# A graph kernel on Trainium2: running edge counts made by TensorE instead of scans on VectorE, in a new order of work

## The chip, the cores and the metric

The kernel runs on all 8 cores of one Trainium2 chip. Each core takes 2 of the 16 batch elements, and the cores share nothing but the inputs. The metric is the device time of the slowest core in microseconds (us). Engines: PE is TensorE, DVE VectorE, ACT ScalarE, POOL GpSimd, SP the engine that issues most DMAs.

## What is computed

Four graph layers with residuals, each behind a layer norm and a relu, on x of 16 x 512 x 128 with one adjacency matrix of 512 x 512 (about 0.4% of its entries and the diagonal are edges):

```python
h = relu(layernorm(x)); x = x + L0(h, adj, ...)   # graph attention, then a GIN sum and an MLP
h = relu(layernorm(x)); x = x + L1(h, adj, W, e, bias)
h = relu(layernorm(x)); x = x + L2(h, adj, ...)   # Chebyshev: L and 2 L L - 1
h = relu(layernorm(x)); x = x + L3(h, adj, ...)   # attention over index pairs
```

The change concerns L1, whose attention matrix is built from the number that each edge has in row-major order:

```python
m = adj > 0
idx = cumsum(m.reshape(-1)) - 1
vals = e[0][idx].reshape(adj.shape)      # e has 128 entries, a later index takes the last
A = softmax(where(m, vals, NEG), axis=1)
out = (A * eye) @ (h @ W[0]) + (A * (1 - eye)) @ (h @ W[1]) + bias
```

## The kernel before

All data stay in SBUF. A matrix of 512 x 512 is held as T = 4 tiles of 128 rows; x and its layers as 4 tiles of 128 nodes for each of the 2 batch elements (a number behind a step's name, as in weigh.1, is the batch element). adj_n is the adjacency by rows, adj_t its transpose. Matrices that need precision are split in two f16 parts (high and low).

Each engine has a list of steps in ORDER, written out by hand, and runs it strictly in that order; semaphores join the engines. SP issues x, adj_n, the biases, the vectors, adj_t and last the weights, and ACT issues the columns and the first three weight matrices.

Beside the batch chain there is a preparation chain for the matrices, woven into the same lists. The steps that matter here:

- DVE edges (L588) makes edge = adj_n > 0 in f16. DVE count (L593) runs four scans, one for each tile, which give the running number of edges in a row; its last column is the row's count. DVE number (L612) multiplies them with edge, so that a place without an edge holds 0.
- PE edge_starts (L1058 to L1074) counts the edges of each column, in two halves, with one-column matmuls (L1065), and then, from the row counts, the edges ahead of each row (L1072, L1073) into the bank prep0. DVE row_starts, row_counts, row_ends, pick, pick_ends and late_0 to late_4 work on these columns of 128x4. DVE degrees refines the root of the degrees for POOL's deg_diag.
- PE picked (L1082, L1085) gathers rows of number into prep1; one_hot compares them. edge_args (L651), edge_max (L656), edge_exp (ACT), edge_scale and edge_low make the softmax weights. late_edges (L645) and late_diag (L738, two operations) serve rows whose edges come after the 128th.
- PE att_0 to att_3 build the transposed attention in prep0 and prep1, and ACT's att steps (L422) read them out; DVE att_own takes the diagonal, PE own_spread spreads it.
- PE d_spread, ACT deg_row (L439), POOL lap0 and lap1 (L339) and lap_eye (L344), ACT lap_high (L442), POOL lap_low make the Laplacian. POOL runs its list in order too: deg_diag stands ahead of gin_low0 (L320).

The batch chain: x_turn (PE, then ACT), project, score_cols and score_rows on PE; ACT gat_mask (L391, from edge); DVE scores (L836, reads a bank and gat_mask); ACT scores (L481) and exp (L487); PE weigh (transposes, L1182), DVE weigh (L853), PE heads (L1189); DVE heads_stats to heads_shift, with ACT heads_root between; ACT gat_out (L491, L492), POOL gat_low, PE gin, ACT gin, PE mlp_in; DVE mlp_stats, mlp_join, f_root (L788, L791, L794) and mlp_shift (L805), with ACT f_root between; ACT mlp_apply, PE mlp_turn, ACT mlp_turn, PE mlp_out. Each later layer is the same in kind: DVE stats, join, root (the same three lines), shift, apply (DVE half, ACT half), ACT high, DVE low, then matmuls over nodes (off, lap) and by weights (l1_base, l1_out, u, l2_base, l2_out), with ACT's off (L508) copying the sum. m_root, n_root and p_root belong to L1, L2 and L3.

PE starts with warm_up(11) and then, as its first step, warm_up(6): matmuls of 512 columns whose result isn't used (L1027).

## Time and profile before

| what | value |
|---|---|
| median of 2 runs | 114.37 us (113.7 and 115.04) |
| the profiled execution, its time | 113.28 us |
| its span on the slowest core (core 2) | 111.6 us |
| spans of the 8 cores | 110.8 to 111.6 us |
| mean granted TensorE clock by core | 0.951 to 0.969 |

The span runs from the first to the last instruction of a core; the execution's time also holds what lies around it. The clock is a share of TensorE's full 2.4 GHz. A start in a timeline is us from the span's start; a group such as x4 is one row, with the time from the start of its first to the end of its last instruction. Neighbouring instructions of one engine overlap by some 0.1 us at their ends. A bracket at a row's end is the idle time of the engine before it and what ended it.

### The profile page before, as it was taken

The page shows a single profiled execution, that of the slowest core. Times are in us where ns is not written, and L with a number is a line of the kernel's source. Part 1 is how long each engine was busy: PE and PEld are TensorE (multiplying, and loading weights), DVE is VectorE, ACT ScalarE, POOL GpSimd, SP SyncE. Part 2 cuts the span into 40 slices and gives each one's busy share as a digit, 9 for nine tenths or more (in the row PEclk, how much of TensorE's full clock was granted, in tenths as well). Part 3 has the DMA queues.
Part 4 walks back from the last instruction along what each step waited for, and adds up shares of the span by engine and source line. Part 5 has one row for each costly group of instructions (what it writes and reads, how often), then busy time and mean ns, then how long its engine had stood idle before and what let it go on. Part 6 is the DMA issues. An engine that isn't in the chain of part 4 may idle for free.

```text
span 111.6 us, 2101 instructions; the slowest of 8 cores (110.8 to 111.6 us)
## 1 busy us (share of the span) xinstructions
PE 93.6 (84%) x697; PEld 70.6 (63%) x697; DVE 84.8 (76%) x350; ACT 68.6 (61%) x165; POOL 25.5 (23%) x32
## 2 busy tenths in 40 slices
PE   4963899988979678897887888999999987993980
PEld 1332887956969425474645456677987975893970
DVE  0159999899799999997985966956562487969761
ACT  3016899999996438486779693463543236478320
POOL 7400005278021030409960029400000000000000
PEclk9999555699999999999999999999999999999999
DMA  0999910000000000000000000000000000000005
GB/s 23 223 285 371 342 51 0 9 0 0 3 0 0 0 0 3 0 6 0 0 0 0 6 0 0 0 0 0 6 0 0 0 3 6 3 0 0 0 0 188
DMA packets 1460, 4.26 MB, mean 38 GB/s; under 512 B 293, under 2 KB 554, under 8 KB 1194
## 3 DMA queue, kind: packets, MB, share of 16 engines
q1 hardware_dynamic: 1162, 3.94, 10.5%
q10 hardware_dynamic: 288, 0.20, 1.2%
q8 instruction: 5, 0.08, 0.3%
q14 instruction: 5, 0.04, 0.1%
HBM read 3.61 MB, written 0.52 MB: 37 GB/s over the span
## 4 chain that ended last, share of the span: by engine, by line
DVE 39%; PE 38%; ACT 11%; DMA 6%; issue 4%; SPq 0%; DVEq 0%; ACTq 0%
PE bank L1131 8%; DMA x_all<-x 6%; DVE s_t L836 4%; PE bank L1295 4%; PE bank L1189 3%; PE bank L1146 3%; PE bank L1164 3%; DVE g_pt L853 2%; PE bank L1137 2%; PE bank L1141 2%; PE bank L1138 2%; DVE f_rstd L805 2%; DVE g_y L877 2%; DVE s_t L892 2%; PE bank L1270 2%
## 5 line engine op out<-in xcount | busy, mean ns | idle before, releaser
L1131 PE MATMUL bank<-w,s_e 128*128 128x128 f32 x80 | 10.7, 279 | 0.4 <-ACT s_e L500 0.4
L1131 PEld LDWEIGHTS bank<-w,s_e 128*128 128x128 f32 x80 | 9.9, 191 | 1.0 <-ACT s_e L500 0.6
L1189 PE MATMUL bank<-s_h,g_pt 128*128 128x128 f32 x64 | 7.7, 278 | 0.0
L1189 PEld LDWEIGHTS bank<-s_h,g_pt 128*128 128x128 f32 x64 | 7.3, 192 | 0.2
L349 POOL TENSOR_TENSOR lap_t<-lap_f,lap_t 128x1024 f16<-128x1024 f32 x2 | 4.7, 2352 | 8.5 <-ACT lap_t L442 8.5
L1027 PE MATMUL bank<-ones 128*128 128x512 f16 x17 | 5.2, 475 | 1.6 <-POOL eps_col L288 1.6
L1182 PE MATMUL bank<-ident,s_e 128*128 128x128 f32 x32 | 4.7, 279 | 1.6 <-DVE g_pt L853 1.0
L339 POOL TENSOR_TENSOR lap_f<-lap_s,deg_row 128x1024 f32<-128x1024 f32 x2 | 4.8, 2417 | 3.8 <-ACT deg_row L439 3.8
L487 ACT ACTIVATE s_e<-s_e,s_s 128x512 f32<-128x512 f32 x8 | 5.7, 713 | 0.0
L774 DVE BATCH_NORM_STATS2 s_stats<-x_all 128x6 f32<-128x128 f32 x8 | 1.7, 280 | 5.1 <-DMA x_all<-x 5.1
L1295 PE MATMUL bank<-s_e,s_t 128*128 128x128 f32 x32 | 4.0, 280 | 1.7 <-DVE s_e L1005 1.7
L481 ACT ACTIVATE s_e<-s_t,s_s 128x512 f32<-128x512 f32 x8 | 5.1, 711 | 0.0
L320 POOL TENSOR_TENSOR gin_t<-adj_t,gin_t 128x1024 f16<-128x1024 f32 x2 | 4.4, 2232 | 2.9 <-ACT gin_t L400 2.9
L836 DVE CUSTOM_DVE_ANT_0 s_t<-bank,gat_mask 128x512 f32<-128x512 f32 x8 | 5.0, 687 | 0.0
L1182 PEld LDWEIGHTS bank<-ident,s_e 128*128 128x128 f32 x32 | 3.4, 141 | 2.5 <-ACT s_e L487 2.0
L1124 PE MATMUL bank<-bias_hl,bias_pick 128*128 128x512 f16 x10 | 4.2, 425 | 0.9 <-ACT s_e L495 0.9
L1295 PEld LDWEIGHTS bank<-s_e,s_t 128*128 128x128 f32 x32 | 3.7, 192 | 2.0 <-issue 2.0
L853 DVE TENSOR_TENSOR g_pt<-bank,adj_t 128x512 f32<-128x512 f32 x8 | 4.9, 678 | 0.0
L1027 PEld LDWEIGHTS bank<-ones 128*128 128x128 f16 x17 | 1.9, 119 | 4.4 <-issue 1.8
L362 POOL TENSOR_TENSOR s_e<-g_hg,s_e 128x512 f16<-128x512 f32 x2 | 2.3, 1158 | 10.5 <-ACT g_hg L492 10.5
L945 DVE TENSOR_TENSOR s_e<-bank,s_e 128x512 f16<-128x512 f32 x2 | 1.4, 690 | 4.4 <-ACT s_e L521 4.4
L593 DVE TENSOR_TENSOR_SCAN count<-edge 128x512 f16<-128x512 f16 x4 | 4.6, 1204 | 0.0
(296 smaller groups left out, 281.1 us busy)
## 6 DMA issues: line engine op xcount, KB each, us to landing
adj_n<-adj_rows SPq DMA_DIRECT2D x1, 1024.0 KB, 9.0
adj_t<-adj_cols SPq DMA_DIRECT2D x1, 1024.0 KB, 10.8
w<-weights SPq DMA_DIRECT2D x1, 576.0 KB, 11.6
x_all<-x SPq DMA_DIRECT2D x2, 256.0 KB, 5.2
out<-x_all SPq DMA_DIRECT2D x2, 256.0 KB, 2.0
w<-weights ACTq DMA_DIRECT2D x1, 192.0 KB, 6.4
rows<-vectors SPq DMA_DIRECT2D x1, 192.0 KB, 8.5
cols<-columns ACTq DMA_DIRECT2D x1, 4.0 KB, 4.4
```

The lines of the kernel that those rows point to most:

```text
L339: pool.tensor_tensor(lap_f[:, h], lap_s[:, h], deg_row[:].unsqueeze(1).broadcast_to([P, TH, N]), ALU.mult).then_inc(S["lap_made"], 1)
L349: pool.tensor_tensor(lap_t[:, 1, h], lap_f[:, h], lap_t[:, 0, h], ALU.subtract).then_inc(S["lap_low"], 1)
L481: act.activation(s_e[:, q, t], s_t[:, q, t], ACT.Prelu, bias=s_s[:, q, 0, t:t + 1], alpha=0.2).then_inc(S["s_lrelu"], 1)
L487: act.activation(s_e[:, q, t], s_e[:, q, t], ACT.Exp, bias=s_s[:, q, 4, t:t + 1], accum_out=s_s[:, q, 5, t:t + 1]).then_inc(S["s_exp"], 1)
L593: ins = dve.tensor_tensor_scan(count[:, t], edge[:, t], edge[:, t], 0.0, ALU.add, ALU.max)
L836: dve.tensor_tensor_reduce(out=s_t[:, q, t], in0=bank_b[q][:], in1=gat_mask[:, t], scale=1.0, scalar=FLOAT_MIN, op0=ALU.add, op1=ALU.max, ...
L853: dve.tensor_tensor(g_pt[:, q, :, t * P:(t + 1) * P], tiled(weigh_bank[q][t][:]), adj_t[:, :, t * P:(t + 1) * P], ALU.mult).then_inc(S["g_ ...
L1027: pe.matmul(prep0[:], ones16[:], ones16[:].unsqueeze(1).broadcast_to([P, T, P]), start=True, stop=True)
L1131: ins = pe.matmul(b[:, c], f[:, c], m, start=(first and t == 0), stop=(last and t == T - 1))
L1182: ins = pe.transpose(weigh_bank[q][t][:, j * P:(j + 1) * P], s_e[:, q, t, j * P:(j + 1) * P], ident[:])
L1189: ins = pe.matmul(bank_a[q][:, t * P:(t + 1) * P], g_pt[:, q, j, t * P:(t + 1) * P], s_h1[:, q, j], start=(j == 0), stop=(j == T - 1))
L1295: pe.matmul(bank_b[q][:, c], p_e[:, q, j, c], p_g[:, q, j], start=False, stop=False)
```

## The change

The four scans and the multiplication on DVE are gone. DVE makes a second edge matrix, edge_t, from adj_t (edges_t). PE makes the row counts from it with 16 one-column matmuls, and the running counts with five matmuls for each tile of 128 rows: edge_t against a matrix with ones from the diagonal on (from_here), of 512, 384, 256 and 128 columns, and 1024 times the identity (big_eye) against edge, of 512. ACT reads each tile out with a bias of -1024, so that a place with an edge holds its count, and one without holds its count less 1024. The tiles go through prep1 and prep0 in turn; number_1 waits until the row starts and the column counts have been read out of prep0, and number_2 and number_3 wait for the read of the tile two before them. edge_starts is split in column_counts, row_counts and edge_starts. The second of the two warm-ups moves behind x_turn.0, and the lists of all four engines are in a new order. What isn't shown: declarations, and the ends of the lists, in which PE's l2_out.0 now stands behind lap.1 and u_base.1, DVE's late_mask and the l2_stats.1 to l2_apply.1 steps ahead of u_low.0, and pair_negmax.1 ahead of pair_sum2.0.

```diff
@@ -35,42 +37,44 @@
 
 ORDER = {
     "pool": """
-        deg_diag gin_diag gin_low0 gin_low1 gin_fix gat_low.0 gat_low.1 lap0 layer_weights lap1 lap_eye lap_low0
+        layer_weights gin_diag deg_diag gin_low0 gin_low1 gin_fix gat_low.0 gat_low.1 lap0 lap1 lap_eye lap_low0
         lap_low1""".split(),
     "act": """
     "act": """
-        s_root.0 s_root.1 x_apply.0 x_apply.1 x_turn.0 gin_eye x_turn.1 degrees gat_mask scores.0 gin_high
-        project.0 exp.0 scores.1 project.1 exp.1 gin_diag lap_scale heads_root.0 gat_out.0 heads_root.1 gin.0
-        edge_exp gat_out.1 f_root.0 gin.1 mlp_apply.0 deg_row edge_high mlp_turn.0 f_root.1 att_0 att_1
-        mlp_apply.1 att_2 m_root.0 mlp_turn.1 att_3 l1_apply.0 l1_high.0 att_own m_root.1 lap_high l1_apply.1
-        off.0 l1_high.1 n_root.0 off.1 l2_apply.0 l2_high.0 l2_turn.0 lap.0 n_root.1 u_high.0 l2_apply.1
...
+        s_root.0 s_root.1 x_apply.0 gin_eye x_apply.1 x_turn.0 degrees gat_mask project.0 x_turn.1 gin_high
+        scores.0 exp.0 project.1 scores.1 exp.1 gin_diag number_0 heads_root.0 number_1 lap_scale gat_out.0
+        number_2 heads_root.1 number_3 gin.0 gat_out.1 edge_exp f_root.0 gin.1 mlp_apply.0 edge_high f_root.1
+        mlp_turn.0 deg_row mlp_apply.1 att_0 mlp_turn.1 att_1 m_root.0 att_2 att_3 l1_apply.0 m_root.1 l1_high.0
+        att_own lap_high l1_apply.1 off.0 l1_high.1 n_root.0 off.1 l2_apply.0 l2_high.0 l2_turn.0 n_root.1 lap.0
+        l2_apply.1 u_high.0 l2_high.1 l2_turn.1 lap.1 u_high.1 p_root.0 l3_apply.0 l3_turn.0 p_root.1
...
     "dve": """
-        x_stats.0 own_share x_join.0 x_stats.1 s_root.0 x_join.1 x_shift.0 x_apply.0 score_weights s_root.1
-        x_shift.1 x_apply.1 biases edges bias_low count score_src.0 degrees scores.0 row_starts row_counts
-        negmax.0 row_ends pick negmax2.0 empty_rows late_0 score_src.1 pick_ends scores.1 weigh.0 negmax.1
-        late_1 recip.0 negmax2.1 number late_2 heads_stats.0 recip2.0 late_3 heads_join.0 weigh.1 heads_var.0
-        heads_gain.0 heads_root.0 recip.1 heads_shift.0 recip2.1 late_4 heads_stats.1 column_counts edge_args
-        heads_join.1 edge_max heads_var.1 edge_max2 heads_gain.1 edge_negmax heads_root.1 pair_weights
-        heads_shift.1 mlp_stats.0 edge_sum edge_sum2 edge_recip first_col late_from mlp_join.0 one_hot
-        edge_recip2 edge_scale f_root.0 late_w_high late_from2 mlp_shift.0 late_edges late_w_low late_diag
-        mlp_stats.1 edge_low mlp_join.1 f_root.1 mlp_shift.1 mlp_out.0 l1_stats.0 l1_join.0 m_root.0 l1_apply.0
-        late_none l1_shift.0 att_own mlp_out.1 l1_stats.1 l1_join.1 l1_low.0 column_none own.0 m_root.1
...
+        x_stats.0 x_join.0 x_stats.1 s_root.0 x_join.1 own_share x_shift.0 x_apply.0 score_weights s_root.1
+        x_shift.1 biases bias_low edges x_apply.1 edges_t scores.0 row_counts score_src.0 negmax.0 empty_rows
+        negmax2.0 row_starts row_ends pick degrees late_0 score_src.1 pair_weights column_counts scores.1
+        weigh.0 recip.0 negmax.1 late_1 pick_ends recip2.0 negmax2.1 late_2 heads_stats.0 edge_args heads_join.0
+        weigh.1 heads_var.0 heads_gain.0 heads_root.0 recip.1 heads_shift.0 heads_stats.1 recip2.1 heads_join.1
+        late_3 late_from heads_var.1 edge_max heads_gain.1 late_4 heads_root.1 late_from2 edge_max2
+        heads_shift.1 edge_negmax late_edges mlp_stats.0 first_col mlp_join.0 one_hot edge_sum edge_sum2
+        late_none f_root.0 mlp_shift.0 edge_recip edge_recip2 edge_scale mlp_stats.1 late_w_high mlp_join.1
+        late_w_low edge_low f_root.1 mlp_shift.1 late_diag mlp_out.0 l1_stats.0 l1_join.0 mlp_out.1 l1_stats.1
+        m_root.0 l1_join.1 l1_shift.0 l1_apply.0 att_own m_root.1 l1_low.0 own.0 pair_masks l1_shift.1
+        l1_apply.1 l1_low.1 l1_out.0 l2_stats.0 l2_join.0 own.1 n_root.0 l2_shift.0 l2_apply.0 column_none
...
     "pe": """
-        warm_up score_weights x_turn.0 x_turn.1 score_cols.0 score_cols.1 score_rows.0 edge_starts project.0
-        project.1 score_rows.1 pair_weights weigh.0 heads.0 weigh.1 heads.1 gin.0 mlp_in.0 picked gin.1 d_spread
-        mlp_in.1 edge_turn mlp_turn.0 mlp_base.0 att_0 att_1 mlp_out.0 att_2 mlp_base.1 mlp_turn.1 att_3
-        mlp_out.1 own_spread l1_turn.0 off.0 l1_base.0 l1_out.0 l1_turn.1 off.1 l1_base.1 l1_out.1 l2_turn.0
...
+        score_weights x_turn.0 warm_up project.0 score_rows.0 column_counts score_cols.0 x_turn.1 row_counts
+        pair_weights edge_starts score_rows.1 score_cols.1 project.1 number_0 weigh.0 heads.0 number_1 weigh.1
+        heads.1 number_2 number_3 gin.0 picked mlp_in.0 gin.1 d_spread mlp_in.1 edge_turn mlp_turn.0 mlp_base.1
+        mlp_base.0 mlp_out.0 att_0 mlp_turn.1 att_1 mlp_out.1 att_2 att_3 own_spread l1_turn.0 off.0 l1_base.0
+        l1_out.0 l1_turn.1 off.1 l1_base.1 l1_out.1 l2_turn.0 lap.0 u_base.0 u.0 l2_base.0 l2_turn.1 lap.1
...
@@ -293,6 +304,13 @@
                                fill=0.0, base=0, channel_multiplier=1)
             pool.affine_select(out=tri[:], in_=ones16[:], pattern=[[1, P]], compare_op=ALU.is_gt,
                                fill=0.0, base=0, channel_multiplier=-1)
+            pool.memset(from_here[:, P:], 1.0)
+            pool.affine_select(out=from_here[:, 0:P], in_=ones16[:], pattern=[[1, P]], compare_op=ALU.is_ge,
+                               fill=0.0, base=0, channel_multiplier=-1)
+            pool.memset(no_edge[:], -BIG)
+            link(pool.memset(bigs[:], BIG))
+            pool.affine_select(out=big_eye[:], in_=bigs[:], pattern=[[-1, P]], compare_op=ALU.is_equal,
+                               fill=0.0, base=0, channel_multiplier=1)
...
+                elif name in NUMBER_TILES:
+
+                    t = NUMBER_TILES.index(name)
+                    act.wait_ge(S["consts"], 2)
+                    act.wait_ge(S["number_made"], t + 1)
+                    act.activation(number[:, t], number_bank[t % 2][:], ACT.Identity, bias=no_edge[:]).then_inc(
+                        S["numbers"], 1)
                 elif name == "gin_eye":
...
@@ -586,30 +611,25 @@
                 elif name == "edges":
                     dve.wait_ge(S["adj_n_loaded"], 16)
                     dve.tensor_scalar(edge[:], adj_n[:], 0.0, None, ALU.is_gt).then_inc(S["edges"], 1)
-                elif name == "count":
-
-                    dve.wait_ge(S["edges"], 1)
-                    for t in range(T):
-                        ins = dve.tensor_tensor_scan(count[:, t], edge[:, t], edge[:, t], 0.0, ALU.add, ALU.max)
-                    ins.then_inc(S["edge_counts"], 1)
+                elif name == "edges_t":
+                    dve.wait_ge(S["adj_t_loaded"], 16)
+                    dve.tensor_scalar(edge_t[:], adj_t[:], 0.0, None, ALU.is_gt).then_inc(S["edges_t"], 1)
                 elif name == "row_counts":
-                    dve.wait_ge(S["edge_counts"], 1)
-                    done(dve.tensor_copy(small[:, K_CNT], count[:, :, N - 1]), "row_counts")
+                    dve.wait_ge(S["row_counts"], 1)
+                    done(dve.tensor_copy(small[:, K_CNT], prep0[:, ROW_COUNT:ROW_COUNT + T]), "row_counts")
+                    dve.tensor_copy(count16[:], prep0[:, ROW_COUNT:ROW_COUNT + T]).then_inc(S["edge_counts"], 1)
                 elif name == "empty_rows":
                     after("row_counts")
                     done(dve.tensor_scalar(small[:, K_EMPTY], small[:, K_CNT], 0.0, None, ALU.is_equal), "empty_rows")
                 elif name == "row_starts":
                     dve.wait_ge(S["edge_starts"], 1)
-                    dve.tensor_scalar(start16[:], prep0[:, 0:T], float(N), None, ALU.min)
                     done(dve.tensor_copy(small[:, K_START], prep0[:, 0:T]), "row_starts")
+                    dve.tensor_scalar(start16[:], prep0[:, 0:T], float(N), None, ALU.min).then_inc(
+                        S["starts_read"], 1)
                 elif name == "row_ends":
                     after("row_starts")
                     after("row_counts")
                     done(dve.tensor_tensor(small[:, K_END], small[:, K_START], small[:, K_CNT], ALU.add), "row_ends")
-                elif name == "number":
-
-                    dve.wait_ge(S["edge_counts"], 1)
-                    dve.tensor_tensor(number[:], count[:], edge[:], ALU.mult).then_inc(S["numbers"], 1)
                 elif name == "late_from":
 
 
-                    done(dve.scalar_tensor_tensor(out=small[:, K_T], in0=small[:, K_EMPTY], scalar=-(E + 1.0),
+                    done(dve.scalar_tensor_tensor(out=small[:, K_T], in0=small[:, K_EMPTY], scalar=-2.0 * BIG,
                                                   in1=small[:, K_T0], op0=ALU.mult, op1=ALU.add), "late_from")
                 elif name == "pick":
 
...
@@ -639,7 +659,7 @@
                     ins.then_inc(S["picks"], 1)
                 elif name == "late_edges":
 
-                    dve.wait_ge(S["numbers"], 1)
+                    dve.wait_ge(S["numbers"], T)
...
-                elif name == "edge_starts":
+                elif name == "column_counts":
                     pe.wait_ge(S["consts"], 2)
-
                     pe.wait_ge(S["edges"], 1)
                     for k in range(T):
                         for h in range(2):
@@ -1065,19 +1084,44 @@
                                 pe.matmul(prep0[:, T + 2 * k + h:T + 2 * k + h + 1],
                                           edge[:, h * TH + t, k * P:(k + 1) * P], ones16[:, 0:1],
                                           start=(t == 0), stop=(t == TH - 1))
+                elif name == "row_counts":
+                    pe.wait_ge(S["edges_t"], 1)
+                    for t in range(T):
+                        for k in range(T):
+                            ins = pe.matmul(prep0[:, ROW_COUNT + t:ROW_COUNT + t + 1],
+                                            edge_t[:, k, t * P:(t + 1) * P], ones16[:, 0:1], start=(k == 0),
+                                            stop=(k == T - 1))
+                    ins.then_inc(S["row_counts"], 1)
+                elif name == "edge_starts":
 
                     pe.wait_ge(S["edge_counts"], 1)
                     for t in range(T):
                         for k in range(t):
-                            pe.matmul(prep0[:, t:t + 1], ones16[:], count[:, k, N - 1:N], start=(k == 0), stop=False)
-                        ins = pe.matmul(prep0[:, t:t + 1], tri[:], count[:, t, N - 1:N], start=(t == 0), stop=True)
+                            pe.matmul(prep0[:, t:t + 1], ones16[:], count16[:, k:k + 1], start=(k == 0), stop=False)
+                        ins = pe.matmul(prep0[:, t:t + 1], tri[:], count16[:, t:t + 1], start=(t == 0), stop=True)
                     ins.then_inc(S["edge_starts"], 1)
+                elif name in NUMBER_TILES:
+
+
+                    t = NUMBER_TILES.index(name)
+                    b = number_bank[t % 2]
+                    pe.wait_ge(S["edges"], 1)
+                    pe.wait_ge(S["edges_t"], 1)
+                    if t == 0:
+                        pe.wait_ge(S["pair_weights"], 1)
+                    elif t == 1:
+                        pe.wait_ge(S["starts_read"], 1)
+                        pe.wait_ge(S["column_counts"], 1)
+                    else:
+                        pe.wait_ge(S["numbers"], t - 1)
+                    for k in range(T):
+                        pe.matmul(b[:, k * P:], edge_t[:, k, t * P:(t + 1) * P], from_here[:, 0:N - k * P],
+                                  start=(k == 0), stop=False)
+                    pe.matmul(b[:], big_eye[:], edge[:, t], start=False, stop=True).then_inc(S["number_made"], 1)
                 elif name == "picked":
 
                     pe.wait_ge(S["picks"], 1)
-                    pe.wait_ge(S["numbers"], 1)
-                    pe.wait_ge(S["pair_weights"], 1)
-                    pe.wait_ge(S["column_counts"], 1)
+                    pe.wait_ge(S["numbers"], T)
                     for t in range(T):
                         pe.matmul(prep0[:, 3 * T:3 * T + 1], pick_t[:, t], start16[:, t:t + 1], start=(t == 0),
                                   stop=(t == T - 1))
```

## Rows read from the trace of the kernel before

**Rows 1.** The page, its head and busy us by engine

```profile
span 111.6 us, 2101 instructions; the slowest of 8 cores (110.8 to 111.6 us)
...
PE 93.6 (84%) x697; PEld 70.6 (63%) x697; DVE 84.8 (76%) x350; ACT 68.6 (61%) x165; POOL 25.5 (23%) x32
```

**Rows 2.** Busy time by stretches (PE, PEld, DVE, ACT, POOL, clock, DMA share, GB/s)

```profile
11.30:21.40 10.10, 9.81 (x61) 8.38 (x62) 9.57 (x25) 9.54 (x23) 2.27 (x2) 0.50 0.30 105
...
67.40:91.00 23.60, 23.59 (x219) 19.00 (x219) 14.80 (x57) 9.66 (x22) 3.45 (x2) 1.00 0.00 1
```

**Rows 3.** The chain of waits: start us, us, what

```profile
17.83 0.69 DVE s_t L836
...
64.31 1.80 ACT lap_t L442
...
66.88 0.49 ACT s_t L508
```

**Rows 4.** Timeline of DVE: start us, us, instruction, [idle before]

```profile
11.10 1.21 DVE L588 TENSOR_SCALAR edge<-adj_n 128x2048 f16<-128x2048 f32 x1
...
12.65 4.57 DVE L593 TENSOR_TENSOR_SCAN count<-edge 128x512 f16<-128x512 f16 x4
...
28.41 1.22 DVE L612 TENSOR_TENSOR number<-count,edge 128x2048 f16<-128x2048 f16 x1
...
49.37 1.29 DVE L738 TENSOR_TENSOR late_dhl<-ident,late_w 128x512 f16<-128x512 f16 x2
...
71.45 0.16 DVE L788 SCALAR_TENSOR_TENSOR n_rstd<-n_mv,n_rstd 128x4 f32<-128x4 f32 x1
...
72.04 0.16 DVE L805 SCALAR_TENSOR_TENSOR n_rstd<-n_mv,n_rstd 128x4 f32<-128x4 f32 x1
```

**Rows 5.** Timeline of ACT

```profile
16.13 2.54 ACT L391 ACTIVATE gat_mask<-edge,least 128x512 f32<-128x512 f16 x4
...
23.37 0.71 ACT L487 ACTIVATE s_e<-s_e,s_s 128x512 f32<-128x512 f32 x1
...
32.47 2.56 ACT L435 ACTIVATE lap_s<-adj_t,small 128x512 f32<-128x512 f32 x4
...
49.63 0.62 ACT L439 ACTIVATE deg_row<-bank 128x512 f32<-128x512 f32 x1
```

**Rows 6.** Timeline of PE

```profile
12.47 3.41 PE L1164 MATMUL bank<-score_w,s_fT 128*128 128x1 f32 x16
...
18.71 1.91 PE L1131 MATMUL bank<-w,s_fT 128*128 128x128 f32 x8
...
38.38 0.38 PE L1137 MATMUL bank<-gin_t,s_e 128*128 128x512 f16 x1 [1.05 <-ACT s_e L491]
...
43.48 1.02 PE L1085 MATMUL bank<-number,pick_t 128*128 128x512 f16 x4
...
62.70 0.38 PE L1137 MATMUL bank<-att_t,s_t 128*128 128x512 f16 x1
...
67.42 1.16 PE L1131 MATMUL bank<-w,s_t 128*128 128x128 f32 x8 [0.86 <-ACT s_t L508]
```

**Rows 7.** Timelines of DVE and POOL, 53 to 58 us

```profile
53.00 0.30 DVE L788 SCALAR_TENSOR_TENSOR f_rstd<-f_mv,f_rstd 128x4 f32<-128x4 f32 x1 [0.66 <-ACT f_rstd L383]
...
54.11 2.28 DVE L805 SCALAR_TENSOR_TENSOR f_rstd<-f_mv,f_rstd 128x4 f32<-128x4 f32 x1
...
54.02 2.35 POOL L339 TENSOR_TENSOR lap_f<-lap_s,deg_row 128x1024 f32<-128x1024 f32 x1
...
56.45 1.27 POOL L344 TENSOR_TENSOR lap_f<-lap_f,ident 128x512 f32<-128x512 f32 x1
```

**Rows 8.** DMA issues, us to landing: core 2, then core 1

```profile
adj_t<-adj_cols SPq DMA_DIRECT2D x1, 1024.0 KB, 10.8
...
adj_t<-adj_cols SPq DMA_DIRECT2D x1, 1024.0 KB, 13.5
```

38 lines of the change are left out of this document (23 added, 15 removed).

## The prediction

> **What bounds the kernel now.** I read the page's head first: a span of 111.6 us, with PE busy for 84% of it and DVE for 76% [rows 1]. No engine is full, so the next view is the busy time by stretches [rows 2]. Two stretches matter. From 67.4 to 91.0 PE is busy for 23.59 of 23.60 us: what comes into this stretch earlier leaves it earlier, and nothing else in it counts. From 11.3 to 21.4 PE is busy for 9.81 of 10.10 us, but at a granted clock of 0.50 (1.2 GHz), and DVE is busy for 9.57.
>
> The chain of waits says who sets the end [rows 3]. At 17.83 it is on DVE with the first scores, and at 64.31 on ScalarE: the conversion lap_high (1.80 us) stands in front of the copy of the attention sum for batch 0, which starts at 66.88, and PE sits idle for 0.86 us until its matmuls begin at 67.42 [rows 6]. The timeline of DVE shows why the scores start at 17.83: four scans, 4.57 us from 12.65 [rows 4].
>
> The reader is to see one more thing, in the timelines of POOL and DVE from 50 to 58 us [rows 7]. The first of four small DVE operations of f_root.1 and mlp_shift.1 starts at 53.00, and the last, L805, takes 2.28 us from 54.11 for 128x4 numbers. It ends at 56.39; POOL's second lap_f multiplication (54.02, 2.35 us) ends at 56.37. The same four operations in n_root.0 run from 71.45 to 72.20, 0.75 us [rows 4]. So 53.00 to 56.39 is 3.39 us where 0.75 are needed: 2.64 us of standing behind POOL, on the way to the second batch's mlp_apply.
>
> **The change, part by part.** I walk the new orders with durations of the profiled execution (core 2, 113.28 us; its span is 111.6, 1.68 us lie outside it). The median of the runs shown is 114.37, 1.09 above that execution. Times named below are estimates in the time of this trace.
>
> 1. Scans. Removed from DVE: 4.57 us of scans and the multiplication of 1.22 us [rows 4], 5.79 in all. Added on DVE: edges_t, which has the shape of edges, 1.21 us [rows 4], and a copy of 0.16 at most. Net 4.4 us less. This isn't worth 4.4 us, as two other things come next. First, scores.0 needs gat_mask on ScalarE, whose four tiles run from 16.13 to 18.67 [rows 5]; with x_turn.1 moved behind it, it starts some 0.9 us earlier. Second, edges_t needs adj_t, which lands 10.8 us after its issue on this core and 13.5 us after it on core 1 [rows 8], 2.7 us later. With the issue near 3.0 that is about 13.8 and 16.5; on core 1 scores.0 then can't start before 16.5 + 1.2 = 17.7, so it gains nothing there. After scores.0 comes a new round trip, row_counts on DVE, edge_starts on PE, row_starts on DVE: some 0.6 us; degrees (0.6) and the copy pair_weights (0.2) now also stand ahead of scores.1, while pick_ends (1.05) has left. The next gate is exp.0 on ScalarE, at 23.37 now [rows 5]. ScalarE has the same work ahead of it in both orders, less one idle gap of 0.5 before x_turn.1. I get exp.0 at 22.9 on core 2 and 0.2 later than now on core 1. Bounds at heads.0: 0.5 earlier to 0.3 later; I take 0.2 earlier.
>
> 2. PE. Added: 16 one-column matmuls and four number tiles of 512+384+256+128+512 columns. A 512-column f16 matmul is worth about 0.21 us (four in 1.02 with their tail, [rows 6]), a tile so 0.76 us, all four 3.0. number_0 lies in the wait for exp.0, number_1 in the wait for DVE's weigh.1, number_2 and number_3 (1.5 us) ahead of gin.0, where PE now sits idle for 1.05 us until 38.38 [rows 6]. That gives 0.4 of delay there: cost 0 to 0.5.
>
> 3. ScalarE. Added: four reads of 128x512 out of PSUM, as deg_row (0.62 with its tail, about 0.5 apart) [rows 5]: 2.0 us in idle time around 35 to 41. But lap_scale (2.56 us, [rows 5]) moves from ahead of heads_root.0 to behind it and ends at about 38.1, where gat_out.0 now starts at 37.6. So gin.0 comes 0.4 later by this too; it is the same 0.4 as in 2, not another.
>
> 4. DVE from 34 to 48. The multiplication is gone from a gap, so it gives nothing. edge_args goes ahead of weigh.1 (0.3), but edge_max now stands behind heads_var.1. heads_shift.1 should end 0.25 earlier, and gin.1 and mlp_apply.0 follow at 0.2 to 0.3 earlier. late_edges waits for all four number tiles; the last is read at about 40.8 and wanted at 44.0, so it costs nothing.
>
> 5. The stall. deg_row goes behind mlp_turn.0 (from 49.63 [rows 5] to about 51.8), and POOL's multiplications of lap_f start behind it, at about 52.3; layer_weights leave this place for an early one, in POOL's idle time before 20 us. f_root.1 runs at 51.2 to 51.9, ahead of POOL. So the 2.64 us go. What is late next? late_diag, two operations of 0.64 us (1.29 together, [rows 4]), runs on DVE from 51.9 to 53.2, and POOL's request falls into it. If DVE keeps its turn, att_0 begins at 53.3 behind mlp_out.0. POOL's three operations (two of 2.4 and one of 1.27 us [rows 7]) then run to 59.3, and m_root.0 at 58.2 waits for the last, 1.1 us. If POOL gets in between the two, the second half of late_diag ends at 55.7 instead, and with it the attention tiles, which is the second rival.
>
> The row shows DVE held to POOL's end for operations with both inputs in SBUF [rows 7]. A rule of the Trainium skill (SBUF — State Buffer, section Who interferes with whom) speaks against the change: a VectorE instruction with two SBUF inputs contends with a GpSimd instruction that reads SBUF, and the later one blocks for its whole length. By the rule late_diag and m_root.0 (both with two SBUF inputs) are exposed, and the sum is the 1.2 below or nothing; by a reading in which only f_root.1 could be hit, it would be near 2.6. The trace so far agrees with the rule.
>
> 6. Order behind it. ScalarE takes l1_high.0, att_own, lap_high, l1_apply.1, off.0 as before, but starts on them some 0.4 earlier. With m_root.0 held, off.0 on PE starts at 62.35 against 62.70 [rows 6], lap_high ends at 64.7, off.0 is copied at 65.6 and PE's l1_out.0 starts at 66.2 without the idle 0.86, against 67.42. That is 1.2 us. Then the full stretch hands it on [rows 2]. l2_out.0 moves behind lap.1 and u_base.1: the same matmuls in a stretch without gaps, 0. In the tail pair_negmax.1 goes ahead of pair_scale.0: 0.1 either way.
>
> Sum: 0.2 earlier at heads.0, at most 0.4 later at gin.0, 0.3 earlier at gin.1, 2.64 of stall gone, some 1.1 of it given back to m_root.0 and the rest to the attention tiles, 1.2 us at the door of the full stretch. 113.28 - 1.2 = 112.1 for the profiled execution, 114.37 - 1.2 = 113.2 for the median. Smallest and largest for this case: 0.4 and 2.2.
>
> **The rivals.**
> - Both holds miss: POOL's operations fall between late_diag and m_root.0, and m_root.0 isn't held. For it: the walk is within 0.3 us of either. Then off.0 starts 1.3 earlier on PE, ScalarE's copies too, and the front adds up to 0.5 more where the slowest core isn't one with a late adj_t. Gain 2.3 to 3.5: 3.0, 111.4. Against it: POOL has 6.1 us of work to place there, and DVE has operations with two SBUF inputs all along.
> - No net gain: POOL gets in between the halves of late_diag. att_0 comes at 55.7, the last attention tile is read 0.8 later than now, off.0 starts 1.0 later and only the missing 0.86 of idle time brings it back. 0 to 0.4 either way: 114.3. For it: POOL's request falls inside late_diag by the walk.
> - Slower: PE's clock. Six warm-up matmuls leave the start and go behind x_turn.0, so PE does less before it has to run the prologue. It stands at 0.50 from 11.3 to 21.4 now [rows 2]. If it stays there through the new order, PE needs 2.6 us for six warm-ups, 2.1 for project.0 (1.91 for its eight matmuls and the bias [rows 6]), 1.9 for score_rows.0, 0.6 for the column counts, 1.7 for score_cols.0 (half of the 3.41 for both batches [rows 6]) and about 1.0 for x_turn.1: from 11.3 to 21.1, all of it now ahead of ScalarE's x_turn.1. gin_high, scores.0 and exp.0 queue behind that, and exp.0 comes at 25.8 instead of 23.37, 2.4 later. With 0.9 of the gains behind it left, the time is 1.5 us longer, 115.9. It decides from x_turn.1 on PE later than 18.1, where ScalarE comes free. Against it: warm_up and project.0 now follow x_turn.0 without a gap, and before the clock rose at 21.4 PE had run projections and score_rows without a gap.
> - That the counts on PE don't unload DVE can't be: the scans leave the program.
>
> **How the numbers follow.** Forecast 0.50, both holds miss 0.22, no net gain 0.17, slower 0.11. Likeliest: 113.2, its own range 112.1 to 114.0. The range of 8 in 10 takes in most of the first rival and the whole of the second and third, 111.0 to 115.9. A measurement of this kernel tells about 2%, 2.3 us, from no change. Faster by more needs the first rival nearly whole and a little of the forecast's edge: 0.24. Slower by more (over 116.7) needs the clock with nothing behind it: 0.07. The rest is 0.69.
>
> **What would show it.** Right: scores.0 on DVE at 16.4 to 17.7; exp.0 on ScalarE within 0.5 of 23.37; L805's counterpart for batch 1 short and ahead of POOL's first lap_f; one DVE operation of 128x4 or 128x512 among late_diag and m_root.0 stretched to the end of a POOL operation; PE full from about 66.2. Wrong: no such stretched operation and a gain over 2.3 (first rival); late_diag of over 2 us (second); PE's clock at 0.50 after 16 us and ScalarE idle ahead of x_turn.1 (third). A gain that already stands at heads.0 by over 0.5 us would make step 1 wrong.

## The result, and the profile after

The changed kernel takes 115.0 us in the median against 114.36 us for the kernel before, measured beside it: ratio 1.0076, 95% interval 1.0053 to 1.0100. It is 0.8% slower, where I had forecast 1.0% faster (112.1 for the profiled execution, 113.2 for the median). The profiled execution took 114.64 us.

The time lies in my range of 8 in 10 (111.0 to 115.9), but outside the forecast's own range and on the other side of no change.

Times of single instructions below come from it or from the profiled execution of the experiment named. Ratios and averages leave out executions in a slower state (one die over 1 per cent longer at a lower clock, or the whole over 1.5 per cent above the fastest of its kernel), and b_useful, with one execution of six outside it, has no ratio. The spans of the cores, and their mean granted clock:

```profile
core 0: 111.9 us, clock 0.954
core 1: 109.9 us, clock 0.969
core 2: 109.7 us, clock 0.969
core 3: 109.8 us, clock 0.969
core 4: 112.3 us, clock 0.954
core 5: 108.7 us, clock 0.969
core 6: 108.6 us, clock 0.969
core 7: 111.4 us, clock 0.954
```

Before, the eight lay between 110.8 and 111.6 [rows 1]. Now five are 1 to 3 us shorter, as forecast or better, and three are as long or longer; the time is that of the slowest. So the first question is what sets cores 0, 4 and 7 apart. I marked two events on each core in the timeline of PE, the start of heads.0 and of lap.0, and read when the granted clock stood at half:

| core | heads.0 | lap.0 | span | clock at 1.2 GHz after it had risen |
|---|---|---|---|---|
| 0 | 28.97 | 74.3 | 111.9 | from 19.9 to 26.7 |
| 4 | 29.49 | 74.9 | 112.3 | from 20.3 to 27.2 |
| 7 | 28.27 | 73.6 | 111.4 | from 19.3 to 26.1 |
| 2 | 26.62 | 72.0 | 109.7 | from 17.6 to 24.4 |
| 1, 3 | 27.15, 26.82 | 72.4, 72.2 | 109.9, 109.8 | none |
| 5, 6 | 25.89, 25.88 | 71.2, 71.1 | 108.7, 108.6 | none |
| before, core 2 | 27.08 | 74.0 | 111.6 | none after 21.4 |

From lap.0 to the end it is 37.5 to 37.9 us everywhere, before too. From heads.0 to lap.0 it is 46.9 us on every core before and 45.2 to 45.4 on every core after: 1.6 us gained, more than the 1.0 that I had summed. What sets the cores apart happens ahead of heads.0, and there cores 5 and 6 gained 1.2 us on core 2 before while core 4 lost 2.4 (before, the eight had heads.0 at 26.3 to 27.1).

It isn't one execution only. Over the executions on record (for the kernel before, those measured beside the experiments), the average of the eight spans and the slowest of them are:

| kernel | executions | average core | slowest core |
|---|---|---|---|
| before | 91 | 111.4 | 112.3 |
| changed | 28 | 110.4 | 113.0 |

The average core gained 1.0 us, about what was forecast, and the slowest lost 0.7. In 26 of the 28 executions the slowest core had a mean clock of 0.955 or less. In the changed kernel cores with a mean clock of 0.984 average 108.0 us, those near 0.969 109.6, those near 0.954 111.7 and those near 0.94 113.0 (nine cores lie elsewhere); before, where no core lay under 0.947, the step from 0.962 and more to 0.955 and less is only from 111.2 to 111.6.

Busy time by stretches (PE, PEld, DVE, ACT, POOL, clock, DMA share, GB/s), core 0, then core 5:

```profile
17.00:20.00 3.00, 1.63 (x31) 1.55 (x32) 2.96 (x14) 2.05 (x3) 2.45 (x4) 0.98 0.02 5
20.00:23.00 3.00, 3.00 (x17) 1.97 (x14) 1.97 (x14) 3.00 (x6) 0.62 (x1) 0.50 0.01 3
```

```profile
17.00:20.00 3.00, 3.00 (x44) 2.51 (x43) 2.54 (x16) 2.35 (x4) 0.88 (x1) 1.00 0.02 5
20.00:23.00 3.00, 2.80 (x23) 2.23 (x21) 2.93 (x16) 3.00 (x6) 1.68 (x2) 1.00 0.01 3
```

Core 0's PE was busy for 1.63 us of the 3.00 up to 20.0, about where its clock fell (19.9), core 5's for all of them. The timeline of PE on core 0 shows what it stood at, and what the lower clock then cost:

```profile
17.23 0.55 PE L1091 MATMUL bank<-ones,edge_t 128*128 128x1 f16 x16 [0.69 <-DVE edge_t L616]
...
19.81 0.18 PE L1101 MATMUL bank<-count,tri 128*128 128x1 f16 x1 [1.14 <-DVE count L620]
...
20.09 2.05 PE L1203 MATMUL bank<-s_fT,score_w 128*128 128x512 f32 x2
21.94 1.71 PE L1208 MATMUL bank<-score_w,s_fT 128*128 128x1 f32 x8
...
23.89 1.92 PE L1175 MATMUL bank<-w,s_fT 128*128 128x128 f32 x8
```

Core 5, where nothing is waited for until weigh.0:

```profile
19.03 1.10 PE L1203 MATMUL bank<-s_fT,score_w 128*128 128x512 f32 x2
19.97 0.95 PE L1208 MATMUL bank<-score_w,s_fT 128*128 128x1 f32 x8
...
20.99 1.05 PE L1175 MATMUL bank<-w,s_fT 128*128 128x128 f32 x8
...
23.37 2.68 PE L1226 MATMUL bank<-ident,s_e 128*128 128x128 f32 x16 [0.57 <-ACT s_e L512]
```

From the end of edge_starts to weigh.0 core 0 needs 26.92 - 20.09 = 6.8 us, core 5 needs 23.37 - 19.03 = 4.3. The wait of row_counts for edges_t is new. That of edge_starts for the counts isn't: before, PE waited 1.4 to 2.0 us there on cores 0, 4, 6 and 7, but the clock was already at 1.2 GHz at that time and rose behind it.

Is it the wait that costs, or the clock? Cores 6 and 7 answer it, as adj_t landed 12.1 us after its issue on both. On core 6 the clock stood at 1.2 GHz from 7.7 to 14.6, so PE came late to the counts and hardly waited. On core 7 it stood there only from 9.0 to 12.5, so PE came 1.4 us earlier, and waited. Core 6, then core 7:

```profile
18.97 0.18 PE L1101 MATMUL bank<-count,tri 128*128 128x1 f16 x1
...
23.36 2.68 PE L1226 MATMUL bank<-ident,s_e 128*128 128x128 f32 x16 [0.35 <-ACT s_e L512]
```

```profile
19.06 0.18 PE L1101 MATMUL bank<-count,tri 128*128 128x1 f16 x1 [1.14 <-DVE count L620]
...
26.22 2.17 PE L1226 MATMUL bank<-ident,s_e 128*128 128x128 f32 x16
```

edge_starts begins within 0.1 us on both: the wait only used up PE's lead. But weigh.0, behind the same work, starts 2.9 us apart, and heads.0 2.4 us apart, with the clock at 1.2 GHz from 19.3 to 26.1 on core 7. Cores 3 and 4, where adj_t took 13.1 and 13.5 us, are such a pair too: edge_starts at 20.2 and 20.4, heads.0 at 26.8 and 29.5. So a late adj_t alone doesn't make a core slow; PE that arrives early, stands, and loses its clock does.

What PE waits for on core 0, in DVE's timeline:

```profile
15.95 1.23 DVE L616 TENSOR_SCALAR edge_t<-adj_t 128x2048 f16<-128x2048 f32 x1 [3.69 <-DMA adj_t<-adj_cols]
17.09 0.68 DVE L856 CUSTOM_DVE_ANT_0 s_t<-bank,gat_mask 128x512 f32<-128x512 f32 x1
...
19.60 0.15 DVE L620 CAST count<-bank 128x4 f16<-128x4 f32 x1
```

DVE has room (3.69 us idle), but edges_t waits for adj_t, scores.0 stands behind it, and the counts that PE wants are copied behind scores.0. ScalarE isn't what holds core 0: exp.0 starts at 22.38 there and at 22.42 on core 5 (21.0 to 23.7 on the eight; before, 22.5 to 23.4).

The POOL stall, DVE and then POOL on core 0:

```profile
53.57 0.16 DVE L808 SCALAR_TENSOR_TENSOR f_rstd<-f_mv,f_rstd 128x4 f32<-128x4 f32 x1
...
54.16 0.16 DVE L825 SCALAR_TENSOR_TENSOR f_rstd<-f_mv,f_rstd 128x4 f32<-128x4 f32 x1
54.24 1.28 DVE L758 TENSOR_TENSOR late_dhl<-ident,late_w 128x512 f16<-128x512 f16 x2
...
60.89 0.54 DVE L808 SCALAR_TENSOR_TENSOR m_rstd<-m_mv,m_rstd 128x4 f32<-128x4 f32 x1
```

```profile
54.84 5.22 POOL L357 TENSOR_TENSOR lap_f<-lap_s,deg_row 128x1024 f32<-128x1024 f32 x2 [6.46 <-ACT deg_row L464]
60.14 1.27 POOL L362 TENSOR_TENSOR lap_f<-lap_f,ident 128x512 f32<-128x512 f32 x1
```

The four operations take 0.75 us again instead of 3.39 [rows 7]. late_diag isn't cut in two: POOL's first operation starts inside it, and the two take 2.61 us each against 2.4, so POOL seems to have waited for DVE here. m_root.0 is held, but for 0.4 us to POOL's end at 61.41, not for 1.1. And at the door of the full stretch the idle 0.86 has gone, while another wait has grown from 0.61 to 1.80:

```profile
63.39 0.39 PE L1158 MATMUL bank<-own_diag,ones 128*128 128x512 f16 x1 [1.80 <-DVE own_diag L752]
...
64.27 0.38 PE L1181 MATMUL bank<-att_t,s_t 128*128 128x512 f16 x1
...
67.97 1.06 PE L1175 MATMUL bank<-w,s_t 128*128 128x128 f32 x8
```

From off.0 to l1_out.0 that is 3.7 us against 4.72 [rows 6].

### The profile page after: what moved, and what is told of

It is laid out like the page before. It is cut to its first block, busy times and chain, and to the rows that moved or that the text cites. A ratio compares the mean times of both kernels' runs of the same rounds, so it can differ in the third digit from the quotient of the medians.

```text
span 111.9 us, 2187 instructions; the slowest of 8 cores (108.6 to 112.3 us)
## 1 busy us (share of the span) xinstructions
PE 96.8 (87%) x733; PEld 72.5 (65%) x733; DVE 79.4 (71%) x347; ACT 70.6 (63%) x169; POOL 26.9 (24%) x37
## 4 chain that ended last, share of the span: by engine, by line
PE 54%; DVE 23%; DMA 12%; issue 4%; ACT 3%; SPq 2%; DVEq 0%; ACTq 0%
PE bank L1175 12%; DMA adj_t<-adj_cols 12%; PE bank L1181 4%; PE bank L1182 4%; PE bank L1185 4%; PE bank L1339 3%; PE bank L1190 3%; PE bank L1233 3%; DVE s_t L856 2%; DVE s_t L912 2%; DVE g_pt L873 2%; PE bank L1314 2%; DVE g_y L897 2%; PE bank L1226 2%; PE bank L1203 2%
## 5 line engine op out<-in xcount | busy, mean ns | idle before, releaser
L1047 PE MATMUL bank<-ones 128*128 128x512 f16 x17 | 7.6, 629 | 1.6 <-POOL eps_col L299 1.6
L969 DVE SCALAR_TENSOR_TENSOR x_all<-bank,x_all 128x512 f32<-128x512 f32 x2 | 1.4, 692 | 5.5 <-PE bank L1304 5.5
L447 ACT ACTIVATE att_t<-bank 128x512 f16<-128x512 f32 x8 | 4.3, 599 | 0.9 <-PE bank L1152 0.9
L1226 PE MATMUL bank<-ident,s_e 128*128 128x128 f32 x32 | 4.2, 274 | 0.3 <-DVE g_pt L873 0.2
## 6 DMA issues: line engine op xcount, KB each, us to landing
rows<-vectors SPq DMA_DIRECT2D x1, 192.0 KB, 10.8
```

What stands on the lines that cost most here:

```text
L1047: pe.matmul(prep0[:], ones16[:], ones16[:].unsqueeze(1).broadcast_to([P, T, P]), start=True, stop=True)
L1226: ins = pe.transpose(weigh_bank[q][t][:, j * P:(j + 1) * P], s_e[:, q, t, j * P:(j + 1) * P], ident[:])
```

## The experiments

Ratios are to the kernel before, measured beside the version, with the 95% interval. My theory ahead of them: behind heads.0 the change gains 1.6 us; ahead of it PE's clock falls a second time on single cores, and the slowest core pays. The rivals: the waits themselves cost it, or the counts on PE do.

**Filler in the two waits** (a_fill). Edit: `fill(4)` ahead of row_counts' wait and `fill(6)` ahead of edge_starts', each filler a 512-column matmul into a bank that nobody reads.

```
+            def fill(count):
+                for _ in range(count):
+                    pe.matmul(bank_b[1][:], ones16[:], ones16[:].unsqueeze(1).broadcast_to([P, T, P]), start=True,
+                              stop=True)
...
+                    fill(4)
                     pe.wait_ge(S["edges_t"], 1)
```

> The changed kernel with ten more 512-column matmuls of ones (four ahead of PE's wait for edge_t, six ahead of its wait for the row counts; they write a bank that isn't in use yet). Theory 1, PE's short waits between 16 and 20 us let its clock fall a second time on some cores, and those cores set the end: no core shows a granted clock of 0.50 between 20 and 27 us, heads.0 starts at most 1.3 us later than in the changed kernel on the cores that don't wait, all spans lie within 1.5 us of each other, and the slowest core ends 0.8 to 2 us earlier than the changed kernel's 112.3 (ratio to the kernel before 0.985 to 0.995). Theory 2, the slow cores are slow because adj_t lands late there: the clock doesn't matter, the slowest core ends 0 to 2 us later (ratio 1.01 to 1.03).

Measured: 1.0049 (0.9989 to 1.0109), between the two theories. In the front only core 3 still fell (at 20.6), but core 2 fell at 62.7, behind the wait at own_spread, and was the slowest with 113.3 us.

**The waits filled with useful work** (b_useful). Edit, PE's order: `pair_weights score_rows.1 score_cols.1 row_counts project.1 edge_starts number_0` behind x_turn.1.

> The changed kernel with PE's order changed alone: pair_weights, score_rows.1 and score_cols.1 ahead of row_counts, project.1 ahead of edge_starts, so that the two waits have work in front of them and nothing is added. Theory 1 (second fall of the clock, caused by the waits): the fall goes or gets rarer, the slowest core ends 1 to 3 us earlier than the changed kernel's 112.3, ratio to the kernel before 0.975 to 0.99. Theory 2 (late adj_t itself): score_rows.1 and project.1 come earlier, but DVE's chain behind edge_t is the same, so less than 0.5 us, ratio 1.0 to 1.01. A price in both: row_counts come later on PE, DVE's row_counts wait for them, up to 1 us on the cores without a late adj_t.

Measured: no ratio; its six executions took 115.2 to 118.4 us, beside 114.1 for the kernel before, so the gain of theory 1 isn't there. On core 0 row_counts came at 20.45, and DVE's copy of it, score_src.0 and what follows waited 2.30 us; PE then stood for 2.61 us ahead of number_0, and the clock fell at 23.8 to 26.9 on every core (on core 1 again at 65.0). I had moved the wait, not filled it.

**The stall put back** (d_stall). Edit: ScalarE `mlp_apply.0 deg_row edge_high mlp_turn.0 f_root.1`, POOL `lap0 layer_weights lap1` and deg_diag behind gin_diag.

> The changed kernel with ScalarE's deg_row back ahead of edge_high, mlp_turn.0 behind it and f_root.1 behind that, and POOL's layer_weights back between lap0 and lap1. Step 5 of the prediction (2.64 us of standing behind POOL are gone, about half of it given back): f_root.1 to mlp_shift.1 stand behind POOL's lap_f again, 2 us or more for four operations, and every core ends 0.8 to 2 us later than in the changed kernel: ratio to the kernel before 1.015 to 1.025. Rival (the stall was off the path): within 0.3 us of the changed kernel, ratio 1.005 to 1.01.

Measured: 1.0683 (1.0629 to 1.0736), where 1.5 to 2.5 per cent had been expected. Timeline of DVE, then of POOL, core 0:

```profile
49.85 2.21 DVE L743 CAST late_w<-small 128x4 f16<-128x4 f32 x1
...
53.27 2.26 DVE L811 SCALAR_TENSOR_TENSOR f_rstd<-f_rstd 128x4 f32<-128x4 f32 x1
...
55.77 1.11 DVE L825 SCALAR_TENSOR_TENSOR f_rstd<-f_mv,f_rstd 128x4 f32<-128x4 f32 x1
```

```profile
49.69 2.35 POOL L357 TENSOR_TENSOR lap_f<-lap_s,deg_row 128x1024 f32<-128x1024 f32 x1 [3.87 <-ACT deg_row L464]
...
53.18 2.33 POOL L357 TENSOR_TENSOR lap_f<-lap_s,deg_row 128x1024 f32<-128x1024 f32 x1
55.59 1.27 POOL L362 TENSOR_TENSOR lap_f<-lap_f,ident 128x512 f32<-128x512 f32 x1
```

In the new order of DVE three operations of 128x4 meet a POOL operation, not one, so this isn't the stall of before but a larger one: late_w_high, which used to run elsewhere, ends with POOL's first. Each should take 0.15; they take 2.21 + 2.26 + 1.11, some 5.1 us too many, and PE stands for 5.4 us ahead of the attention tiles. A rule of the Trainium skill (SBUF — State Buffer, section Who interferes with whom) counts casts among the operations that can contend with GpSimd, when their operands meet the conditions of a faster mode, beside those with two SBUF inputs. The first row agrees, a cast with one input and 2.21 us.

**deg_row alone** (g_deg_row). Edit: ScalarE `mlp_apply.0 deg_row edge_high f_root.1 mlp_turn.0`, POOL as in the changed kernel.

> The changed kernel with ScalarE's deg_row alone back ahead of edge_high; POOL keeps the new order, layer_weights early. If the POOL work from 49.7 us on is what holds DVE: late_w_high is held once (about 2 us), and one operation of f_root.1 or mlp_shift.1 a second time; POOL's three last operations follow one another without layer_weights between and end at 55.7 instead of 56.9, so heads.0 to lap.0 takes 49.5 to 50.5 us (51.5 with both back, 45.3 in the changed kernel), ratio 1.04 to 1.05. If layer_weights' place makes the larger part: heads.0 to lap.0 under 48 us, ratio under 1.025.

Measured: 1.061 (1.0494 to 1.0726) from two executions, heads.0 to lap.0 51.1 to 52.1 us, more than expected. Nearly the whole of it is deg_row's place; what layer_weights' place adds, 0.7 per cent, is within the intervals.

**Scans back, orders kept** (e_scans_new_order). Edit: `count` and `number` on DVE as before, edges_t and the number tiles out, everything else in the changed orders.

> The kernel before (four scans and the multiplication on DVE, no number tiles) with the new orders; count stands where edges_t stood, number behind negmax2.1, and the column counts are made in edge_starts as before. If the loss comes from the waits of PE for edge_t and the row counts: PE waits for the scans instead, from about 16 to 18, scores.0 starts at 17.0 to 17.5 on every core, and the clock falls a second time on some or all cores, 112 to 114 us of span, ratio 1.0 to 1.02. If the counting on PE itself costs what is lost, this kernel has the gain of the order without it: ratio 0.98 to 0.99.

Measured: 0.9968 (0.9916 to 1.0019), spans of 109.1 to 110.8 on five cores and 112.4 or 112.5 on three. So at equal orders the counts on PE cost 1.0076 - 0.9968, 1.1 per cent. heads.0 to gin.0 takes 11.4 us here and 12.1 with the number tiles, but heads.0 to lap.0 is 45.2 or 45.3 us on the cores whose clock doesn't fall there, against 45.2 to 45.4: what the counts cost, they cost ahead of heads.0. The three long cores show the same event in other places, cores 2 and 6 behind 2.0 and 1.6 us in which PE waits for exp.0, core 3 at 61.1, at own_spread. Cores 0 and 4 waited 1.4 us for exp.0 and kept their clock. Core 2, by stretches:

```profile
20.00:24.00 4.00, 1.96 (x16) 1.58 (x15) 3.90 (x18) 4.00 (x9) 2.31 (x3) 1.00 0.01 2
24.00:31.50 7.50, 6.34 (x32) 5.74 (x31) 6.84 (x23) 5.88 (x14) 3.94 (x2) 0.54 0.01 3
```

**More filler, and one in the late wait** (h_fill_all). Edit: `fill(12)` at row_counts, `fill(6)` at edge_starts, `fill(7)` into bank_a[1] ahead of own_spread's wait.

> The changed kernel with filler matmuls of 512 columns on PE in three waits: 12 ahead of row_counts' wait, 6 ahead of edge_starts' wait, 7 ahead of own_spread's wait at 61 to 63 us (into banks that nobody reads then). Theory, that the second fall of the clock sets the slowest core: no core's clock falls after 14 us, no core is over 111.5 us; 12 fillers cost the cores whose adj_t is early up to 1 us at heads.0, so heads.0 at 26.5 to 28.5, ratio 0.985 to 1.000. Rival, that the waits for adj_t and the counts themselves set the slowest core and the clock only follows: the latest heads.0 stays at 29, ratio 1.005 to 1.012.

Measured: 1.0051 (1.0006 to 1.0096). No clock falls again on any core, and the kernel is still no faster than before: heads.0 at 27.6 to 29.8. By its numbers this is the rival's case. But DVE's timeline, core 0, shows another cause than the rival's:

```profile
20.73 0.16 DVE L619 COPY small<-bank 128x4 f32<-128x4 f32 x1 [0.61 <-PE bank L1102]
20.81 0.15 DVE L620 CAST count<-bank 128x4 f16<-128x4 f32 x1
20.88 0.21 DVE L849 TENSOR_SCALAR s_s<-bank,score_w 128x4 f32<-128x4 f32 x1
```

The filler itself is late: DVE waits for row_counts now, and score_src.0, on which exp.0 hangs, stands behind it. So 12 filler matmuls were too many, and cost every core: the average core takes 111.8 us here against 110.4 in the changed kernel, while the slowest lies only 1.2 us above the average instead of 2.6. The falls took the spread with them, and the filler's own price took the gain.

**Scans with filler** (i_scans_fill). Edit: e_scans_new_order with `fill(6)` into bank_a[0] ahead of weigh.0 and `fill(7)` at own_spread.

> The version with scans on DVE in the changed orders (0.997 without filler, three cores of 112.4 us whose clock fell at 23.5 to 24.9 us beside five of 109.1 to 110.8) with 6 filler matmuls ahead of weigh.0 and 7 ahead of own_spread's wait. Theory: the falls at 23.5 to 24.9 and at 61 us vanish, the slowest core is 110.8 or less, ratio 0.975 to 0.988. Rival, that those cores are late for another reason: spans of 112.4 stay, ratio 0.994 to 1.003.

Measured: 0.9897 (0.9854 to 0.9940), a little less than the theory had; all spans from 108.6 to 110.4, no fall behind 20 us.

**The front as before, the rest changed** (f_front_before). Edit: the kernel before with its own orders up to heads.0 and those of the change behind it; POOL's layer_weights first.

> Before's program (scans and number multiplication on DVE) with before's orders up to the first heads, and the changed orders behind them (late_diag, f_root.1, deg_row, layer_weights and what follows). Theory, that the changed kernel gains about 1.6 us behind heads.0 and loses it ahead of it where PE's granted clock falls a second time: heads.0 starts on PE at 26.3 to 27.1 us as before, no core's clock falls between 21.4 us and the end of its work, heads.0 to lap.0 takes 45.3 us (46.9 before, 45.3 in the changed kernel), all eight spans lie within 1 us at 109 to 110: ratio 0.983 to 0.990. Rival, that the changed orders behind heads.0 give nothing and the counts on PE cost the 0.8 per cent: ratio 0.998 to 1.003.

Measured: 1.0544 (1.0461 to 1.0628), a miss that had nothing to do with the question. On four cores one group of four operations took 2.87 to 4.89 us (1.13 on the others), DVE and then POOL on core 2:

```profile
22.69 4.89 DVE L636 SCALAR_TENSOR_TENSOR pick_t<-krow,small,ge 128x128 f16<-128x128 f32 x4
```

```profile
22.84 4.33 POOL L320 TENSOR_TENSOR gin_t<-adj_t,gin_t 128x1024 f16<-128x1024 f32 x2 [1.30 <-ACT gin_t L400]
```

POOL's gin_low began 0.15 us behind the start of pick_ends, whose four parts make 1.13, and held what was left of them to its own end at 27.17. On core 0 it started at 22.91, with pick_ends from 22.08, and nothing was held.

**The same, with layer_weights in POOL's idle time** (f2_front_before). Edit, POOL: `deg_diag gin_diag gin_low0 gin_low1 gin_fix layer_weights`; DVE's copy pair_weights ahead of column_counts.

> As f_front_before, but POOL's layer_weights stand behind gin_fix, in its idle time, so that gin_low starts where it did before, at 23.0, behind DVE's pick_ends and not in it (in f_front_before it started 0.2 us earlier on the disturbed cores, and pick_ends took 4.89 us in place of 1.13); pair_weights stand next to column_counts on DVE. Theory: heads.0 at 26.3 to 27.1, no second fall of the clock, heads.0 to lap.0 45.3 us (46.9 before), ratio 0.983 to 0.990. Rival, that the orders behind the first heads give nothing: 0.998 to 1.003. If pick_ends is hit again on some core: over 1.03.

Measured: 0.9970 (0.9927 to 1.0013), outside what the theory gave. heads.0 to lap.0 is 45.3 us, six spans are 109.0 to 110.2, and yet the median gains only 0.3 per cent. One core shows why, core 1, by stretches:

```profile
60.00:61.50 1.50, 0.00 (x0) 0.00 (x0) 1.45 (x9) 1.47 (x5) 0.00 (x0) 1.00 0.00 0
61.50:65.00 3.50, 3.49 (x11) 1.86 (x12) 2.77 (x9) 3.10 (x5) 0.01 (x1) 0.52 0.02 5
```

Behind the idle time at own_spread the clock falls, heads.0 to lap.0 takes 47.9 us there, and the core ends at 112.5.

**That wait filled, in four versions** (n_front_before_fill, s_scans_late_fill, m_late_fill, l_apart_late_fill). Edit each time: `fill(7)` into bank_a[1] ahead of own_spread's wait.

> As f2_front_before (before's orders up to the first heads, the changed ones behind; 0.997, seven spans of 109.0 to 111.3 and one of 112.5 whose clock fell at 61.6 us), with the 7 filler matmuls ahead of own_spread's wait. Theory, that the 1.6 us gained behind heads.0 are lost to that one fall: no core's clock falls between 24 and 108 us, spans 109.0 to 110.5 (but for a core whose adj_n lands late), ratio 0.983 to 0.989. Rival, that the fall isn't what keeps the gain away: 0.994 to 1.000.

Measured: 0.9884 (0.9819 to 0.9948), 112.77 us against 113.83, the fastest ratio of the study. No fall behind 24 us; the spans:

```profile
core 0: 110.3 us, clock 0.954
core 1: 110.5 us, clock 0.964
...
core 3: 109.4 us, clock 0.969
...
core 7: 109.9 us, clock 0.969
```

> As e_scans_new_order (scans on DVE, all orders changed; 0.997), with the 7 fillers ahead of own_spread's wait but without the 6 ahead of weigh.0 that i_scans_fill (0.990) had too. If the late fall is the larger loss: ratio 0.988 to 0.993. If the falls at 23.5 to 24.9 us are: three cores or so of 112.4 again, ratio 0.993 to 0.998.

Measured: 0.9925 (0.9870 to 0.9980). The clock still fell at 23.4 to 25.1 on five cores, with spans of 109.4 to 110.7.

> The changed kernel with the 7 filler matmuls ahead of own_spread's wait alone; its front untouched. If only the second fall at 19 to 20 us sets the slowest core, the median stays: ratio 1.004 to 1.010, three or so cores over 111.4. If a fall of the clock behind the 1.80 us of idle PE at own_spread, on some core in most executions, carries part of the loss, that part comes back: ratio 0.996 to 1.002, with falls at 19 to 20 us still there in the profile.

Measured: 1.0025 (0.9957 to 1.0094), between the two cases; core 5, which fell at 20.8, sets it with 112.8.

**Counts on PE with its order mended** (k_counts_apart, l_apart_late_fill, t_pair_early). Edit, PE:

```
-        score_weights x_turn.0 warm_up project.0 score_rows.0 column_counts score_cols.0 x_turn.1 row_counts
-        pair_weights edge_starts score_rows.1 score_cols.1 project.1 number_0 weigh.0 heads.0 number_1 weigh.1
+        score_weights x_turn.0 warm_up project.0 score_rows.0 column_counts score_cols.0 x_turn.1 pair_weights
+        row_counts score_rows.1 score_cols.1 edge_starts project.1 number_0 weigh.0 heads.0 number_1 weigh.1
```

> The changed kernel with one change of PE's order: pair_weights, row_counts, score_rows.1, score_cols.1, then edge_starts, project.1, in place of row_counts, pair_weights, edge_starts, score_rows.1, score_cols.1, project.1; no filler. So 1.9 us of work that is ready (1.10 and 0.95 less their tails) stands in the wait of edge_starts for DVE (1.14 us on cores 0, 4 and 7), and 0.9 us in that for edges_t. Theory, that PE's in-order queue standing at edge_starts, and the clock that falls behind that idle time, make the late cores: no fall at 19 to 21 us, heads.0 at 25.9 to 27.0 on all cores, no core over 110.5, ratio 0.980 to 0.992. Rival, that the late adj_t alone makes them late: heads.0 still at 28 to 29.5 on three or so, ratio 1.000 to 1.008.

Measured: 1.0022 (0.9981 to 1.0064), the rival's ratio, but not its reason: edge_starts' wait is 0.28 us on core 0, heads.0 is at 26.6 to 27.6 on all cores and the late three are gone. Three cores still fell ahead of heads.0 (at 17.7, 22.3 and 23.2) without being late there; core 4, which fell at 60.8, sets the span with 112.2.

> As k_counts_apart, with 7 filler matmuls of 512 columns into a bank that nobody reads ahead of own_spread's wait (1.80 us of idle PE at 60 to 63 us), where the clock fell on single cores of three experiments (62.7, 65.0 and 61.1 us; 3.3 us at half speed and 2 to 3 us of span each time). Theory: 0 to 0.5 per cent better than k_counts_apart, since it takes away what happens on some core in some executions; spans as there. Rival, that the filler delays own_spread: 0.3 us later, ratio 0.003 higher.

Measured: 0.9926 (0.9881 to 0.9970). The four pairs with and without the late filler give -0.9, -0.4, -0.5 and -1.0 per cent: the intervals of the last pair don't meet, those of the others do, and all four have one sign.

A new wait was left in both, 1.5 us at number_0 on most cores, for DVE's copy of pair_weights. t_pair_early moves that copy from behind score_src.1 to behind negmax.0.

> As l_apart_late_fill (counts on PE, score_rows.1 and score_cols.1 ahead of edge_starts, filler ahead of own_spread; 0.993), with DVE's copy pair_weights moved from behind score_src.1 to behind negmax.0. In l_apart_late_fill and k_counts_apart PE waits 1.50 us at number_0 for that copy (from 21.4 to 22.9 on core 0 of k_counts_apart), and the clock fell there on two cores of the latter. Theory: that wait becomes one for exp.0 at weigh.0, of 0.7 us at most, heads.0 comes 0.5 to 0.9 earlier (26.5 to 27.3 on cores that don't fall in the wait for edges_t), ratio 0.985 to 0.991. Rival, that exp.0 on ScalarE holds weigh.0 anyway: heads.0 as in l_apart_late_fill, ratio 0.991 to 0.996.

Measured: 0.9923 (0.9882 to 0.9964), as the rival had it: weigh.0 then waits for exp.0 (0.65 to 1.01 us on seven cores) instead. Against s_scans_late_fill (0.9925) the counts on PE now show no cost and no gain.

**Warm-up** (c_warm_first). Edit: warm_up as PE's first step.

> The changed kernel with the six warm-up matmuls back as PE's first step instead of behind x_turn.0. If they hold the clock up early (they stand at 10.6 to 12.7 us in the changed kernel): without them the clock comes back only at 21 us or so, as before, heads.0 at 28 to 30 on all cores, ratio 1.01 to 1.03. If their place is of no account: the clock back at 13 to 15 us, the three late cores as before, ratio 1.000 to 1.010.

Measured: 1.0142 (1.0058 to 1.0227) from two executions. On two cores the clock stayed low from 10.4 or 10.8 for 17 us, with heads.0 at 30.0 and 30.3. The other six had heads.0 at 25.5 to 29.5, and the interval meets that of the changed kernel, so the move of warm_up helps if anything.

## Why the prediction was wrong

- **Step 1 failed, in its bounds at heads.0 ("0.5 earlier to 0.3 later").** Measured against core 2 before: 1.2 earlier to 2.4 later. I took exp.0 on ScalarE as the gate of heads.0 throughout (it came at 21.0 on core 2, where I had 22.9, and at up to 23.7 on the others), and called the round trip over row_counts and edge_starts 0.6 us of DVE. On PE it takes 2.0 us on core 0, from the end of row_counts at 17.78 to 19.81, as the copy stands behind scores.0. Where PE comes early it stands there for 1.14 us, and the clock then falls: heads.0 comes 2.4 us later on core 7 than on core 6, and 2.7 us later on core 4 than on core 3. The sum had nothing for it.
- **I also forecast one core where the slowest of eight counts.** The average core gained 1.0 us, the slowest lost 0.7. I had noted that adj_t lands 10.8 and 13.5 us after issue [rows 8] and asked only what this does to scores.0, not what PE would then wait for.
- **Step 2**, number tiles at 0 to 0.5 (0.4 taken): heads.0 to gin.0 grew from 11.3 to 12.1, 0.8; without them it is 11.4, so they cost 0.7. Mis-sized, but gone by gin.1. Step 3's lap_scale is hidden, as said.
- **Step 4**, gin.1 0.2 to 0.3 earlier: 17.8 us behind heads.0 against 17.9, 0.1.
- **Step 5** was right in kind: the 2.64 us go, late_diag keeps its turn, m_root.0 is held. The part given back there was 0.4, not 1.1, since on this timeline POOL ends 0.5 us behind m_root.0's start.
- **Step 6**: from heads.0 to l1_out.0 39.0 us against 40.3, 1.3 earlier (1.0 by my sum), 1.6 at lap.0. What I left out is the price of the wait that it opened. own_spread's grew from 0.61 to 1.80 us; I would have called it free, as nothing is late by it. In five experiments the clock of one core of the profiled eight fell behind it (at 60.8 to 65.0; in f_front_before of two), and heads.0 to lap.0 took 47.6 to 48.0 us there instead of 45.4.
- **The third rival** named the right resource in the wrong place. It had the clock stay low for lack of warm-ups; the clock came back at 12 to 16 us (before, at 19.0 to 22.4), and fell again on four cores. Its mark, x_turn.1 later than 18.1, was met on core 1 alone (18.27), which wasn't slow: 109.9 us.

What the 0.8 per cent is made of, step by step: orders behind heads.0, with their late wait filled, -1.2 (n_front_before_fill); the orders ahead of heads.0, +0.4 (s_scans_late_fill); counts on PE in that order, +1.0 (m_late_fill); the late wait unfilled, +0.5 (the changed kernel). The intervals of the last three steps meet, so each size is rough. The counts' share is +1.1 with the late wait unfilled (against e_scans_new_order, where the intervals don't meet), and it goes when the order is mended. Open is what decides which core falls in a given execution: all eight had the same 1.8 us at own_spread, in the changed kernel none fell there, in five experiments one did. Open is also what the front would give with its waits filled and nothing delayed; the 12 filler matmuls don't show it.

## What to carry to other kernels

A wait on TensorE can cost far more than its length: on core 7 a wait that delayed the work behind it by 0.1 us was followed by several us at half the clock, and 2.4 us were lost. So when work moves to TensorE, look at what it waits for, also on cores where TensorE comes there early, put ready matmuls ahead of that wait, and don't count idle time as free just because nothing is late by it; with eight cores the rare fall on one of them is the time. And when an order changes, check each small VectorE operation against what GpSimd runs at that time, on every core.

## What the hardware showed that I had not expected

- Seven matmuls whose result nobody reads, standing in one wait of 1.8 us, came with ratios 0.4 to 1.0 per cent lower in all four pairs (in one the intervals don't meet).
- The granted clock fell from 2.4 to 1.2 GHz behind waits of 1.1 to 2.7 us, with PE busy for 1.63 of the 3.00 us ahead (core 0 of the changed kernel). It cost 2 to 3 us of span where PE's work was on the path, and nothing to be seen on cores 4 and 7 of s_scans_late_fill (fall at 23.4, spans of 109.7 and 109.9 us). Waits of the same length on other cores brought no fall.
- Cores 6 and 7 of the changed kernel began the same work 0.1 us apart, one at each level of the clock, and ended it 3.4 us apart (at 23.0 and 26.4 us).
- A start 0.07 us earlier on GpSimd (22.84 for 22.91), relative to a VectorE operation that came 0.6 later, turned 1.13 us into 4.89.
